# Softmax sums inverted at full width on VectorE, with the products on GpSimd

## The edit

Before, an epilogue copies the sums, transposes them (`dT`, 4 transposes) so that each head's 32 equal values lie in one row, inverts one of each (128x16), copies them wide again, transposes back (`rT`) and multiplies on VectorE out of PSUM. Now VectorE inverts the copied 128x512 sums in place, and GpSimd multiplies; both copies wait until the epilogue ahead has been used (`raw_free`). The plan's entries change with it, and so the order on every engine can.

```diff
     for e, (c, g, kind) in enumerate(epilogues):
-        unit("turn", 0, ("dT", c, g, kind), 440, [("d_raw", c, g, kind)])
-        unit("turn", 0, ("rT", c, g, kind), 440, [("wide", c, g, kind), ("o_raw", c, g, kind)])
-        add("epi", "act", 0, ("d_raw", c, g, kind), 600, last + [("unit", "rT") + epilogues[e - 1]] * (e > 0))
-        add("epi", "act", 0, ("wide", c, g, kind), 620, [("flip", c, g, kind)])
-        add("epi", "act", 0, ("o_raw", c, g, kind), 690, last + [("mix" if kind == 0 else "norm",) + epilogues[e - 1]] * (e > 0))
-        add("norm", "dve", 0, ("flip", c, g, kind), 240, [("unit", "dT", c, g, kind)], empties=("dT", c, g, kind))
-        add("norm", "dve", 0, ("norm", c, g, kind), 700, [("unit", "rT", c, g, kind), ("o_raw", c, g, kind)]
-            + ([("unit", "o", TPC * c - 1)] if kind == 0 and c else []), empties=("rT", c, g, kind))
-        if kind == 1:
-            add("mix", "pool", 2, ("mix", c, g, kind), 4300, [("norm", c, g, kind), ("late",)])
+        last = [("vs", c, g, kind, TPC * (c + 1) - 1)] + [("mix",) + epilogues[e - 1]] * (e > 0)
+        add("epi", "act", 0, ("d_raw", c, g, kind), 600, last)
+        add("epi", "act", 0, ("o_raw", c, g, kind), 690, last)
+        add("recip", "dve", 2, ("recip", c, g, kind), 3400, [("d_raw", c, g, kind), ("o_raw", c, g, kind)])
+        add("mix", "pool", 2, ("mix", c, g, kind), 1350 if kind == 0 else 5700,
+            [("recip", c, g, kind), ("late",)] + ([("unit", "o", TPC * c - 1)] if kind == 0 and c else []))
...
                 if k == "mix":
+                    pool.wait_ge(recip_ready, n + 1)
...
+                    if kind == 0:
+                        nc.gpsimd.tensor_tensor(mixed[:, g], o_raw[:], d_raw[:], ALU.mult).then_inc(raw_free, 1)
+                    else:
+                        link(nc.gpsimd.tensor_tensor(o_raw[:], o_raw[:], d_raw[:], ALU.mult))
                         link(nc.gpsimd.tensor_tensor(o_raw[:], o_raw[:], mixed[:, g], ALU.subtract))
                         link(nc.gpsimd.tensor_scalar(o_raw[:], o_raw[:], scale_h[:, g:g + 1], None, ALU.mult))
...
-                if k == "flip":
-                    free(nc.vector.reciprocal(r_T[:], pt.rearrange("p (b h d) -> p b h d", b=TPC, h=HG)[:, :, :, 0]), ("dT",) + a)
-                if k == "norm":
-                    free(nc.vector.tensor_tensor(mixed[:, g] if kind == 0 else o_raw[:], pt, o_raw[:], ALU.mult), ("rT",) + a)
+                if k == "recip":
+                    dve.wait_ge(raw_ready, 2 * (n + 1))
+                    nc.vector.reciprocal(d_raw[:], d_raw[:]).then_inc(recip_ready, 1)
...
-                    if a[0] == "dT":
-                        for i in range(TPC):
-                            last = nc.tensor.transpose(pt[:, P * i:P * i + P], d_raw[:, P * i:P * i + P], ident[:])
-                    if a[0] == "rT":
-                        for i in range(TPC):
-                            last = nc.tensor.transpose(pt[:, P * i:P * i + P], d_raw[:, P * i:P * i + P], ident[:])
```

More of the change, by code:

```diff
@@ L161, in build_plan @@
     for e, (c, g, kind) in enumerate(epilogues):
-        last = [("vs", c, g, kind, TPC * (c + 1) - 1)]
-        unit("turn", 0, ("dT", c, g, kind), 440, [("d_raw", c, g, kind)])
-        unit("turn", 0, ("rT", c, g, kind), 440, [("wide", c, g, kind), ("o_raw", c, g, kind)])
-        add("epi", "act", 0, ("d_raw", c, g, kind), 600, last + [("unit", "rT") + epilogues[e - 1]] * (e > 0))
-        add("epi", "act", 0, ("wide", c, g, kind), 620, [("flip", c, g, kind)])
-        add("epi", "act", 0, ("o_raw", c, g, kind), 690, last + [("mix" if kind == 0 else "norm",) + epilogues[e - 1]] * (e > 0))
-        add("norm", "dve", 0, ("flip", c, g, kind), 240, [("unit", "dT", c, g, kind)], empties=("dT", c, g, kind))
-        add("norm", "dve", 0, ("norm", c, g, kind), 700, [("unit", "rT", c, g, kind), ("o_raw", c, g, kind)]
-            + ([("unit", "o", TPC * c - 1)] if kind == 0 and c else []), empties=("rT", c, g, kind))
-        if kind == 1:
-            add("mix", "pool", 2, ("mix", c, g, kind), 4300, [("norm", c, g, kind), ("late",)])
+        last = [("vs", c, g, kind, TPC * (c + 1) - 1)] + [("mix",) + epilogues[e - 1]] * (e > 0)
[4 more added lines that the diff above has]
+            [("recip", c, g, kind), ("late",)] + ([("unit", "o", TPC * c - 1)] if kind == 0 and c else []))
     for t in range(NT):
@@ L285, in attention_and_ternary_ffn @@
     cut_no = {key[1:]: n for key, n in number("pool", "cut").items()}
-    epi_no = {(c, g, kind): n for n, (c, g, kind) in enumerate((c, g, kind) for c in range(NCH) for g in range(G) for kind in range(2))}
-    epilogues = list(epi_no)
+    epi_no = {key[1:]: n for key, n in number("pool", "mix").items()}
     acc_done = [slot_no[e + (TPC * (e[0] + 1) - 1,)] + 1 for e in epi_no]
@@ L353, in attention_and_ternary_ffn @@
         d_raw = sb("d_raw", [P, CHUNK])
-        r_T = sb("r_T", [P, TPC, HG])
         mixed = sb("mixed", [P, G, CHUNK])
@@ L434, in attention_and_ternary_ffn @@
         probs_used = sem("probs_used")
-        o_ready = sem("o_ready")
-        d_ready = sem("d_ready")
-        wide_ready = sem("wide_ready")
+        raw_ready = sem("raw_ready")
+        recip_ready = sem("recip_ready")
+        raw_free = sem("raw_free")
         mixed_ready = sem("mixed_ready")
@@ L617, in _ @@
                     n = epi_no[a]
-                    consumed(pool, ("rT", c, g, 0))
-                    consumed(pool, ("rT", c, g, 1))
-                    if n == 1:
+                    pool.wait_ge(recip_ready, n + 1)
+                    if n == 0:
                         pool.wait_ge(late_in, N_LATE_IN)
@@ L625, in _ @@
                                 "p (g h) -> p g h", g=G)[:, :, h]))
-                    link(nc.gpsimd.tensor_tensor(o_raw[:], o_raw[:], mixed[:, g], ALU.subtract))
-                    link(nc.gpsimd.tensor_scalar(o_raw[:], o_raw[:], scale_h[:, g:g + 1], None, ALU.mult))
-                    nc.gpsimd.tensor_tensor(mixed[:, g], o_raw[:], mixed[:, g], ALU.add).then_inc(mixed_ready, 1)
+                    if kind == 0:
+                        if c >= 1:
+                            pool.wait_ge(side_full, unit_no[("o", TPC * c - 1)] + 1)
+                        nc.gpsimd.tensor_tensor(mixed[:, g], o_raw[:], d_raw[:], ALU.mult).then_inc(raw_free, 1)
+                        pool.wait_ge(raw_free, n + 1)
+                    else:
+                        link(nc.gpsimd.tensor_tensor(o_raw[:], o_raw[:], d_raw[:], ALU.mult))
+                        link(nc.gpsimd.tensor_tensor(o_raw[:], o_raw[:], mixed[:, g], ALU.subtract))
+                        link(nc.gpsimd.tensor_scalar(o_raw[:], o_raw[:], scale_h[:, g:g + 1], None, ALU.mult))
+                        link(nc.gpsimd.tensor_tensor(mixed[:, g], o_raw[:], mixed[:, g], ALU.add))
+                        pool.nop().then_inc(raw_free, 1)
+                        pool.nop().then_inc(mixed_ready, 1)
                 if k == "xb":
@@ L730, in _ @@
                     if n >= 1:
[L731 to L737, removed]
+                        act.wait_ge(raw_free, n)
+                    nc.scalar.copy(d_raw[:], acc[:, 1]).then_inc(raw_ready, 1)
                 if k == "o_raw":
@@ L740, in _ @@
                     act.wait_ge(probs_used, acc_done[n])
[L741 to L745, removed]
+                    if n >= 1:
+                        act.wait_ge(raw_free, n)
+                    nc.scalar.copy(o_raw[:], acc[:, 0]).then_inc(raw_ready, 1)
                 if k == "w_abs":
@@ L952, in _ @@
                     free(nc.vector.tensor_tensor(m_lo, pt[0:H], m_hi.bitcast(F32), ALU.subtract), ("mT", c))
-                if k == "flip":
-                    pt = filled(dve, ("dT",) + a)
-                    if epi_no[a] >= 1:
-                        dve.wait_ge(wide_ready, epi_no[a])
-                    free(nc.vector.reciprocal(r_T[:], pt.rearrange("p (b h d) -> p b h d", b=TPC, h=HG)[:, :, :, 0]), ("dT",) + a)
-                if k == "norm":
[L960 to L965, removed]
-                    free(nc.vector.tensor_tensor(mixed[:, g] if kind == 0 else o_raw[:], pt, o_raw[:], ALU.mult), ("rT",) + a)
+                if k == "recip":
+                    n = epi_no[a]
+                    dve.wait_ge(raw_ready, 2 * (n + 1))
+                    nc.vector.reciprocal(d_raw[:], d_raw[:]).then_inc(recip_ready, 1)
                 if k == "o_add":
@@ L1175, in _ @@
                             last = nc.tensor.matmul(pt[:, 0:C], h_lo[:, i], down_T[:, i], start=False, stop=(i == NN - 1))
-                    if a[0] == "dT":
-                        pe.wait_ge(d_ready, epi_no[a[1:]] + 1)
-                        for i in range(TPC):
-                            last = nc.tensor.transpose(pt[:, P * i:P * i + P], d_raw[:, P * i:P * i + P], ident[:])
-                    if a[0] == "rT":
-                        pe.wait_ge(wide_ready, epi_no[a[1:]] + 1)
-                        for i in range(TPC):
```

(4 more changed lines are left out.)

## What the kernel has to compute

```python
scores = jnp.einsum('bhtd,bhsd->bhts', q, k) * scale
scores = jnp.where(causal, scores, NEG)
out = jax.nn.softmax(scores, axis=-1) @ v
...
geo = qp[..., :, None] * kp[..., None, :]
geo = jnp.where(causal, geo, NEG)
geo_out = jax.nn.softmax(geo, axis=-1) @ v
out = out + scales * (geo_out - out)
...
return out @ Wo
```

## The kernel as it stood

| | before |
|---|---|
| median of 3 runs | 786.75 us (784.99 to 791.38) |
| profiled execution | 786.54 us, its span 784.8 us |
| TensorE busy | 712.5 us (91%) |
| ScalarE busy | 473.2 us (60%) |
| VectorE busy | 458.0 us (58%) |
| GpSimd busy | 244.3 us (31%) |
| mean granted TensorE clock | 0.919 of full |
| chain that ended last | PE 73%, DVE 9%, ACT 4%, POOL 3%, issue 3% |

### Profiler output for the unedited kernel

One profiled execution on the slowest core, in us unless ns is written; L12 is line 12 of the kernel. 1 busy time (PEld: TensorE's weight loads), 2 busy tenths in 40 slices (PEclk: granted clock), 3 DMA queues, 4 the chain that ended last, 5 costly groups with the idle time before them and its releaser, 6 DMA issues.

```text
span 784.8 us, 13122 instructions
## 1 busy us (share of the span) xinstructions
PE 712.5 (91%) x4664; PEld 360.8 (46%) x4664; DVE 458.0 (58%) x1038; ACT 473.2 (60%) x805; POOL 244.3 (31%) x374
## 2 busy tenths in 40 slices
PE   2769889989899998999999997999999989989974
PEld 1445444554344345544344434645544635554434
DVE  3798475853565576375465647245666556557652
ACT  3354743058454436754555463588898887888860
POOL 5516452234113013230120003203422534343453
PEclk9977987699799797998999899999999999999996
DMA  8100000000000000000000000000000000000000
GB/s 239 57 2 4 6 8 1 0 3 1 8 2 1 0 1 3 1 6 4 2 1 1 1 1 1 9 1 8 8 8 8 9 8 8 8 8 15 1 2 28
DMA packets 12374, 9.43 MB, mean 12 GB/s; under 512 B 5713, under 2 KB 11729, under 8 KB 12306
## 3 DMA queue, kind: packets, MB, share of 16 engines
q1 hardware_dynamic: 12306, 8.55, 3.8%
HBM read 5.80 MB, written 2.10 MB: 10 GB/s over the span
## 4 chain that ended last, share of the span: by engine, by line
PE 73%; DVE 9%; ACT 4%; POOL 3%; issue 3%; DVEq 0%; POOLq 0%; ACTq 0%
PE acc L1231 31%; PE side L1121 8%; PE scores L1210 8%; PE scores L1214 4%; DVE piece_max L930 3%; PE side L1190 3%; PE side L1098 2%; PE side L1157 2%; ACT probs L725 2%; PE side L1174 2%; PE side L1165 2%; PE side L1175 2%; PE side L1158 2%; PE side L1183 1%; PE side L1104 1%
## 5 line engine op out<-in xcount | busy, mean ns | idle before, releaser
L725 ACT ACTIVATE probs<-scores 128x1024 f32<-128x1024 f32 (+3 forms) x320 | 270.2, 892 | 152.7 <-PE scores L1214 53.3
L1231 PE MATMUL acc<-probs,v_nat 128*32 128x512 f32 (+3 forms) x1280 | 157.2, 564 | 2.0 <-POOL probs L613 2.0
L930 DVE TENSOR_REDUCE piece_max<-side 128x1 f32<-128x512 f32 x167 | 111.7, 688 | 73.4 <-PE side L1121 72.3
L1231 PE MATMUL acc<-probs,ones_all 128*32 128x512 f32 (+3 forms) x1280 | 151.4, 546 | 0.0
L613 POOL TENSOR_SCALAR_AFFINE_SELECT probs<-probs 128x256 f32<-128x256 f32 x128 | 60.0, 481 | 231.9 <-ACT probs L725 230.9
L1121 PE MATMUL side<-k_stack,q_stack 96*128 96x512 f32 (+3 forms) x247 | 100.4, 462 | 5.5 <-DVE piece_max L930 2.9
L1210 PE MATMUL scores<-q_stack,k_stack 98*128 98x512 f32 (+3 forms) x320 | 91.6, 395 | 2.5 <-ACT probs L725 2.3
L1231 PEld LDWEIGHTS acc<-probs,ones_all 128*32 128x32 f32 x1280 | 42.4, 114 | 81.7 <-issue 78.9
L1121 PEld LDWEIGHTS side<-k_stack,q_stack 96*128 96x128 f32 x247 | 45.5, 205 | 74.5 <-issue 49.9
L1210 PEld LDWEIGHTS scores<-q_stack,k_stack 98*128 98x128 f32 x320 | 55.6, 195 | 27.8 <-ACT probs L725 16.6
L1214 PE MATMUL scores<-q_geo,k_geo 10*128 10x512 f32 (+3 forms) x320 | 52.4, 468 | 3.3 <-ACT probs L725 3.2
(11 more groups left out here) (149 smaller groups left out, 1106.7 us busy)
## 6 DMA issues: line engine op xcount, KB each, us to landing
res<-in_L_attn_x_dram SPq DMA_DIRECT2D x4, 512.0 KB, 8.9
out_dram<-res SPq DMA_DIRECT2D x16, 128.0 KB, 1.7
z_buf<-in_L_ffn_W_syn_dram SPq DMA_DIRECT2D x1, 1024.0 KB, 7.5
z_buf<-in_L_ffn_W_out_dram SPq DMA_DIRECT2D x1, 1024.0 KB, 4.7
k_geo<-geo_rows SPq DMA_DIRECT2D x24, 8.0 KB
q_geo<-geo_rows SPq DMA_DIRECT2D x24, 8.0 KB
w_qkv<-in_L_attn_Wq_dram SPq DMA_DIRECT2D x1, 256.0 KB, 4.3
tables<-in_cos_table_dram SPq DMA_DIRECT2D x1, 256.0 KB, 4.5
```

The lines of the kernel that those rows point to most:

```text
L725: nc.scalar.activation(probs[:, slot % 2, pair, :, off:], scores[:, pair, :, off:], ACT.Exp, scale=ATT_SCALE if kind == 0 else 1.0).then_i ...
L930: free(nc.vector.tensor_reduce(piece_max[:, h, p:p + 1], pt, AX.X, ALU.max), ("S",) + a)
L1231: last = nc.tensor.matmul(acc[D * h:D * h + D, part, off:], lhs, probs[:, slot % 2, h // 2, h % 2, off:], start=first, stop=end)
```

## Timing with the edit

The kernel needs nearly the same time, 0.44% less.

| | before | after |
|---|---|---|
| median of 20 runs each | 788.33 us (784.99 to 791.42) | 785.98 us (783.13 to 787.27) |
| ratio, 95% interval | | 0.9956 (0.9943 to 0.997) |
| profiled execution, its span | 786.54, 784.8 us | 785.15, 783.4 us |
| mean granted TensorE clock | 0.919 | 0.896 |

What follows compares the result with a forecast made beforehand. The prediction took TensorE to bound the kernel away from its first 60 and last 35 us. From 786.75 us it took 27 for transposes and added 7 and 2 for reciprocals: 768.75, given as 768 us, within 752 to 787.

Steps and rivals of the forecast that it cites:

- first and largest term: Between the first 60 and last 35 us, TensorE-bound: removing both rounds of transposes gains nearly their full 27 us.
- The second term: Sixteen wide reciprocals on VectorE, 3.4 us each, give back 7 us in the body and 2 us at the end.
- 7 us in the body: Reciprocal blocks ahead of row maxima and the rounding of h give back a quarter of the gain, an estimate.
- 2 us at the end: Last output products: reciprocal and added product enter the chain, last tile's search is held up; 2 us added, an estimate.
- The strongest way to the other side: Reciprocals nearer 6 us delay row maxima and accumulator release; sixteen stalls over 2 us, 797 us; slower by over 1%: 0.10.
- The sum of the terms: Whole kernel: 786.75 - 27 + 7 + 2 = 768.75 us, given as 768.

## Review

### Why the prediction was wrong

The forecast was 768 us, within 752 to 787, faster by over 1% with a chance of 0.74. The change came out at 785.98 us against 788.33, ratio 0.9956: just inside the range, and a gain of 2.4 us where about 19 were forecast.

The step that failed is the first and largest term: that 27 us of transposes taken from TensorE, which is busy 99 of 100 us in the densest stretch, "should come off the end nearly in full". With the changed kernel's reciprocal cut from 512 columns to 16, so that VectorE pays next to nothing while the transposes, the wide copy and VectorE's product are still gone, the kernel took 775.35 us in the changed kernel's order and 772.26 us in an order made for it: all that was removed together is worth 13 to 16 us, not 27. With three quarters of the transposes left out and nothing else changed, about 20 us of TensorE's time, it took 782.11 us against 789.42, a gain of 0.8% (0.5 to 1.1%), and none (ratio 1.0018, 0.9989 to 1.0047) when the order was found anew.

**The main cause of the small gain is that the removal was worth only 13 us with the order kept, and the wide reciprocals took 10.6 us of it. The removal was worth so little mainly because what it saved elsewhere was lost again in three stretches in which VectorE's row maxima, and not TensorE's work, set the pace.** They lie between a chunk's last attention work and the moment when the next chunk's row maxima are ready. Each engine's order is fixed before the launch, and the changed kernel's order leaves 71 row maxima in these stretches where it was 52. In the profiled executions they grew from 45.0 to 58.8 us, 13.8 us more, with VectorE busy in 93% of them, while all the rest became 15.2 us shorter. With the reciprocal cut to 16 columns and the order kept they still took 55.3 us, so 10.3 of the 13.8 us are not the reciprocals'; with three quarters of the transposes left out of the kernel before they took 42.2 us, so they are not the transposes' alone either. When VectorE's row maxima read a quarter of the scores in both kernels, these stretches all but vanished and the same change gained 10 to 13 us (from 763.33 us, or 766.84 with one far execution of four counted in, to 753.55) in place of 2.4. That agrees, but both kernels had new orders there. So the prices of 13 and 10.6 us are measured by runs; that the three stretches hold most of what is missing from the 27 us is read from the traces, and no run changes them alone.

The clock is how it looks on TensorE. Its mean granted clock fell from 0.919 to 0.896 in the two profiled executions, 36 us more at 1.2 GHz, 21 of them in these stretches. Of the 27 us of transposes, 18 came back as busy time of other instructions, mostly matmuls at half clock, 8 as idle time, and 1.4 came off the span. Some of this goes with the execution: over 27 executions of the kernel before and 20 of the changed one the median clocks were 0.915 and 0.901.

The second term, the reciprocals, was sized about right. A 128x512 reciprocal takes 3.348 us, where 3.4 was assumed. I gave them back 7 us in the body and 2 us at the end; they cost 10.6 us with the order kept (785.98 against 775.35 with 16 columns), 4.1 of them at the end. With each kernel in an order made for it they cost 13.7 us (785.98 - 772.26). The order found from the estimates matters more than the operation: with the same reciprocals entered at 250 ns the kernel took 800.0 us. Together the terms close either way: 13.0 us gained and 10.6 lost, or 16.1 gained and 13.7 lost, 2.4 us left.

The strongest way to the other side, reciprocals near 6 us with sixteen stalls and 797 us, did not happen. At the end of the kernel the last copy of the sums is followed by 23.1 us where it was 25.1, so the 2 us that I added there were a gain of 2 us, although the chain now runs through the reciprocal. The sum of the terms, 768.75, rounds to 769 and not to 768; nothing hangs on it.

The misreading was to take a busy share for work. TensorE was busy 23.17 of 24.9 us in a stretch that row maxima paced, at a granted clock of 0.73, so a good part of that busy time was slower matmuls and not more of them. The Trainium skill, Perfetto Trace Analysis, section "Identifying the Most-Contended Engine", warns that TensorE's busy share does not measure how near it is to its limit. This case agrees: 27 us of instructions left, and the busy time fell by 9.1 us.

What stays open: which part of the new epilogue makes the plan leave more row maxima for the three stretches. The reciprocal's entry is not it (71 with 3,400 ns, 67 with 250 ns), nor the transposes' entry (51 with a quarter of it). With a wide reciprocal added to the old epilogue, and the next copy of the sums waiting for it, there were 77. The changed kernel's copies also wait for a later step than before, which would fit, but that was not tried by itself. Open too is why three quarters of the transposes, taken out alone, paid only a third of their 20 us though these stretches did not grow; the granted clock fell with them (medians 0.919 to 0.908). The changed kernel's work in the order of the kernel before was not tried.

### What to carry to other kernels

Before crediting time removed from a busy engine, find the milestones at which another engine hands over (here the row maxima), and ask whether the removal moves them; work saved between two of them can be lost in the wait at the next. Read TensorE's busy time together with its granted clock: here a stretch that was 93% busy at 0.73 of the clock was paced by VectorE. Where a schedule is made from estimated durations, a new long operation must enter it at its true length, and differences of 1 to 2% can be the order's and not the operation's (the same instructions took 785.98 and 800.0 us in two orders): run the change once with the order kept.

### What the runs showed of the hardware

- A VectorE reciprocal of 128x512 f32 took 3,348 ns and one of 128x16 took 248 ns, 6.25 ns for each further column; a maximum over 128x512 takes 686 ns, a fifth. The Trainium skill, VectorE: DVE Perf Modes, section "First, the fixed hardware budget", has reciprocal as an iterative divide with a repeat count of 8. No run here shows that count; the measured ratio to the maximum over as many columns is 4.9.
- In the changed kernel the granted clock was 0.57 to 0.86 in the stretches that wait for row maxima and 0.93 to 0.96 between and behind them. With three quarters of the transposes gone and the order kept, the mean clock of the kernel was lower, 0.908 for 0.919 (medians).
